# Second reading in transfers of two blocks, and wider row pieces in rows 0 to 2

## What was changed

The blocks of the second reading are loaded two at a time: the host lays each two that follow one another side by side (`pairs`, 16 KB in each partition), and one transfer of 2 MB fills two neighbouring slots. 26 pairs take 52 of the 55 blocks; the last three stay single. In rows 0 to 2 a far piece has 4096 columns in two neighbouring slots, so 4 pieces each instead of 8. The plan gives such a load the two neighbours that come free first, SyncE waits for both slots' users, and the prologue counts a load of two slots as two steps (`at`).

```diff
+WIDE_ROWS = 3
+AGAIN = [(g, c) for g in AGAIN_ROWS for c in range(g + BAND[g] + 1, G)]
+PAIRS = (len(AGAIN) - 3) // 2
 def far_pieces(g):
-    cuts = -(-n // RB)
+    cuts = -(-n // (2 * RB if g < WIDE_ROWS else RB))
 def make_steps():
+                if g < WIDE_ROWS:
+                    ld["second"] = dict(ld, second=None, lead=ld)
...
+    singles = [AGAIN[2 * p] for p in range(PAIRS)] + AGAIN[2 * PAIRS:]
+    for t, (g, c) in enumerate(singles):
+        step = new_step("again", g, c, t)
+        if t < PAIRS:
+            ld, (g, c) = step["load"], AGAIN[2 * t + 1]
+            ld["pair"] = t
+            ld["second"] = dict(ld, g=g, c=c, second=None, lead=ld)
 def make_plan(steps):
-        s = min(free_at, key=lambda q: (free_at[q], q))
+        size, ready = 1.0, free_at
+        if ld["second"] is not None:
+            ready = {q: max(free_at[q], free_at[q + 1]) for q in free_at if q + 1 in free_at}
+            size = 2.0
...
+        s = min(ready, key=lambda q: (ready[q], q))
...
+            other["slot"], other["before"] = s + 1, occupant.get(s + 1)
 def layer_kernel(...):
         def wait_load(eng, ld):
+            if ld["lead"] is not None:
+                ld = ld["lead"]
             eng.wait_ge(slot_in[ld["slot"]], 16 * ld["nth"])
...
                     wait_slot(sp, before)
+                if ld["second"] is not None and ld["second"]["before"] is not None:
+                    wait_slot(sp, ld["second"]["before"])
...
+                elif ld["second"] is not None:
+                    sp.dma_start(pool_t[:, ld["slot"]:ld["slot"] + 2], pairs[ld["pair"]]).then_inc(slot_in[ld["slot"]], 16)
```

More of the change, by code:

```diff
@@ L85, in new_step @@
     def new_step(kind, g, c, t):
-        ld = dict(n=len(steps), kind=kind, g=g, c=c, summed=None, far=None, product=None, split=None)
-        steps.append(dict(n=len(steps), kind=kind, g=g, c=c, t=t, load=ld, block=0, deg=None, closes_row=False))
+        ld = dict(n=len(steps), kind=kind, g=g, c=c, summed=None, far=None, product=None, split=None,
+                  second=None, lead=None)
+        steps.append(dict(n=len(steps), kind=kind, g=g, c=c, t=t, load=ld, at=None, block=0, deg=None, closes_row=False))
         return steps[-1]
@@ L98, in make_steps @@
                 fars += 1
-                step["load"]["piece"], step["load"]["far"] = c, fars
+                ld = step["load"]
+                ld["piece"], ld["far"] = c, fars
+                if g < WIDE_ROWS:
+                    ld["second"] = dict(ld, second=None, lead=ld)
             else:
@@ L112, in make_steps @@
             step["fars"] = fars
[L113 to L120, removed]
+    singles = [AGAIN[2 * p] for p in range(PAIRS)] + AGAIN[2 * PAIRS:]
[5 more added lines that the diff above has]
+            ld["second"] = dict(ld, g=g, c=c, second=None, lead=ld)
         if t == 0:
             step["deg"] = G - 1
+    for half in range(2):
+        new_step("xt", None, None, len(singles) + half)["load"]["half"] = half
     steps[-3]["load"]["split"] = G
+    beats = 0
+    for step in steps:
+        n = 1 if step["load"]["second"] is None else 2
+        step["at"] = range(beats, beats + n)
+        beats += n
     return steps
@@ L214, in make_plan @@
             assert pe_step(float("inf")), ld
-        s = min(free_at, key=lambda q: (free_at[q], q))
+        size, ready = 1.0, free_at
+        if ld["second"] is not None:
+            ready = {q: max(free_at[q], free_at[q + 1]) for q in free_at if q + 1 in free_at}
+            size = 2.0
+            while min(ready.values()) == float("inf"):
+                assert pe_step(float("inf")), ld
+                ready = {q: max(free_at[q], free_at[q + 1]) for q in free_at if q + 1 in free_at}
+        s = min(ready, key=lambda q: (ready[q], q))
         ld["slot"], ld["before"] = s, occupant.get(s)
@@ L218, in make_plan @@
         occupant[s] = ld
-        size = 1.0
+        if ld["second"] is not None:
+            other = ld["second"]
+            other["slot"], other["before"] = s + 1, occupant.get(s + 1)
+            other["nth"] = 0 if other["before"] is None else other["before"]["nth"]
+            occupant[s + 1] = other
         if step["kind"] == "far":
             size = ld["piece"][1] * ld["piece"][3] / (RB * TS)
-        begin = max(now["load"], free_at[s] + TURN)
+        begin = max(now["load"], ready[s] + TURN)
         now["load"] = begin + LOAD * size
@@ L230, in make_plan @@
             free_at[s] = now["act"]
+            if ld["second"] is not None:
+                free_at[s + 1] = now["act"]
         elif step["kind"] == "tile":
@@ L248, in make_plan @@
             enqueue_product(ld, True)
+            if ld["second"] is not None:
+                free_at[s + 1] = float("inf")
+                ld["second"]["sum_end"] = ld["second"]["land"] = ld["land"]
+                enqueue_product(ld["second"], True)
     while waiting:
@@ L307, in make_chains, with layer_kernel @@
     return chains, finals, program
-def layer_kernel(nc, xn_dram, xt, adj, adjt, consts, out):
+def layer_kernel(nc, xn_dram, xt, adj, adjt, pairs, consts, out):
     fp32 = mybir.dt.float32
@@ L405, in piece @@
             k, parts, col, width, at = ld["piece"]
-            return tile(ld).rearrange("p r k -> p (r k)")[:, 0:parts * width].rearrange("p (r k) -> p r k", r=parts)
+            slots = pool_t[:, ld["slot"]:ld["slot"] + (1 if ld["second"] is None else 2)]
+            return slots.rearrange("p s r k -> p (s r k)")[:, 0:parts * width].rearrange("p (r k) -> p r k", r=parts)
         def piece_of(a, ld):
@@ L442, in _ @@
                     wait_slot(sp, before)
-                elif ld["slot"] in X_SLOTS or ld["slot"] == SCRATCH_SLOT:
+                if ld["second"] is not None and ld["second"]["before"] is not None:
+                    wait_slot(sp, ld["second"]["before"])
+                if before is None and ld["slot"] in X_SLOTS or before is None and ld["slot"] == SCRATCH_SLOT:
                     sp.wait_ge(x_ready, CH)
@@ L464, in _ @@
             for step in steps:
[L465 to L468, removed]
+                for n in step["at"]:
+                    t = prologue(n, 1)
+                    if t is not None:
+                        pool.wait_ge(var_ready, t + 1)
+                        nc.gpsimd.tensor_tensor(rstd, var, power[:], ALU.pow).then_inc(rstd_ready, 1)
                 g = step["deg"]
@@ L580, in _ @@
                 if kind in ("product", "part", "deg"):
-                    n = u["load"]["n"] if kind == "product" else row_end[u["g"]]
+                    n = steps[u["load"]["n"] if kind == "product" else row_end[u["g"]]]["at"][-1]
                     while made < 2 * CH and PACE * (made // 2) + 3 + made % 2 <= n:
@@ L609, in _ @@
             for step in steps:
[L610 to L620, removed]
+                for n in step["at"]:
+                    t = prologue(n, 0)
+                    if t is not None:
+                        act.wait_ge(xc_ready, t + 1)
+                        nc.scalar.activation(sq, xc, ACT.Square).then_inc(sq_ready, 1)
+                    t = prologue(n, 3)
+                    if t is not None:
+                        act.wait_ge(ht_tp, t + 1)
+                        if t >= 1:
+                            act.wait_ge(x_mm, t)
+                        nc.scalar.activation(h_t.rearrange("p (q i) -> p i q", i=RB),
+                                             h_tp[:].rearrange("p (i q) -> p i q", i=RB), ACT.Copy).then_inc(ht_ready, 1)
                 if step["kind"] == "far":
@@ L693, in _ @@
                                                            ALU.add, ALU.add).then_inc(deg_ready, 1)
[L694 to L725, removed]
+                for n in step["at"]:
+                    t = prologue(n, 0)
+                    if t is not None:
+                        xs = xn[:, CB * F * t:CB * F * (t + 1)].rearrange("p (b f) -> p b f", f=F)
+                        if t == 0:
+                            dve.wait_ge(x_in, 16)
+                            dve.wait_ge(const_in, 32)
+                        else:
+                            dve.wait_ge(ht_tp, t)
+                        link(nc.vector.tensor_reduce(mean.unsqueeze(2), xs, AX.X, ALU.add))
+                        link(nc.vector.tensor_scalar(mean, mean, 1.0 / F, None, ALU.mult))
+                        nc.vector.tensor_tensor(xc.rearrange("p (i h) f -> p h i f", h=2),
+                                                xs.rearrange("p (h i) f -> p h i f", h=2),
+                                                mean.rearrange("p (h i) -> p h i", h=2).unsqueeze(3).to_broadcast(
+                                                    [P, 2, RB, F]), ALU.subtract).then_inc(xc_ready, 1)
+                    t = prologue(n, 1)
+                    if t is not None:
+                        dve.wait_ge(sq_ready, t + 1)
+                        link(nc.vector.tensor_reduce(var.unsqueeze(2), sq, AX.X, ALU.add))
```

(17 more changed lines are left out.)

## What the kernel has to compute

```python
h = jnp.maximum(_layernorm(x, axis=-1), 0.0)
A = adj + I                                   # A.at[idx, idx].add(1.0)
d = jax.lax.rsqrt(A.sum(axis=1))
X = h @ W + b
out = (d[:, None] * A * d[None, :]) @ X
out = (out - out.mean(0)) * jax.lax.rsqrt(out.var(0) + 1e-5) * gamma + beta
y = x + jax.nn.leaky_relu(out, 0.01)
```

## The kernel as it stood

| | |
|---|---|
| time, median of 3 (lowest to highest) | 812.53 us (812.43 to 812.77) |
| profiled execution: time, span | 810.18 us, 808.4 us |
| TensorE busy, VectorE busy, ScalarE busy | 603.1, 524.6, 137.3 us |
| bytes moved, mean rate | 333.36 MB, 412 GB/s |
| DMA packets, all; under 512 B | 50580; 5472 |
| `adjt` loads of 1024 KB, issue to landing | 239, median 16.4 us |
| `adj` pieces of 1024 KB, issue to landing | 46, median 17.9 us |
| `adj` pieces of 768 KB, issue to landing | 12, median 14.9 us |

### Profiler output for the unedited kernel

The page is one execution under the profiler, slowest core; times in us unless marked ns, Lnnn a source line. Parts: engine busy times, 40 slices in busy tenths (PEclk is TensorE's granted clock), DMA queues, the critical chain, the costliest instruction groups (busy, mean ns, idle before and its releaser), DMA issues.

```text
span 808.4 us, 11695 instructions
## 1 busy us (share of the span) xinstructions
PE 603.1 (75%) x4836; PEld 465.4 (58%) x4836; DVE 524.6 (65%) x550; ACT 137.3 (17%) x181; POOL 62.6 (8%) x62
## 2 busy tenths in 40 slices
PE   0334546656565859598969696989898999999893
PEld 0233334344454748486848585767676676788661
DVE  1793875355465869698979899999999950000213
ACT  3704943433322020201010000000000000000002
POOL 0122010000000000000010100000101011011200
PEclk9999556759595959698969697989897999999997
DMA  9999999999999999999999999999999999999996
GB/s 371 422 420 420 420 420 420 421 419 420 404 414 420 420 416 417 416 413 416 421 415 419 410 413 394 419 416 420 420 421 420 418 419 422 420 420 421 420 421 260
DMA packets 50580, 333.36 MB, mean 412 GB/s; under 512 B 5472, under 2 KB 5728, under 8 KB 14432
## 3 DMA queue, kind: packets, MB, share of 16 engines
q1 hardware_dynamic: 50240, 332.42, 99.6%
q10 hardware_dynamic: 288, 0.20, 0.1%
HBM read 330.50 MB, written 2.10 MB: 411 GB/s over the span
## 4 chain that ended last, share of the span: by engine, by line
issue 37%; DVE 28%; PE 20%; DMA 10%; POOL 4%; ACT 1%; DVEq 0%; ACTq 0%; POOLq 0%; SPq 0%
DVE racc L671 23%; PE acc L519 17%; DMA tiles<-adjt_dram 9%; POOL tiles L468 2%; DMA tiles<-consts_dram 1%; POOL dinv L472 1%; PE dps L546 1%; DVE rs L683 1%; POOL y L476 1%; PE dps L537 1%; DVE tiles L711 1%; DVE tiles L702 1%; DVE tiles L704 0%; PE acc L564 0%; ACT tiles L613 0%
## 5 line engine op out<-in xcount | busy, mean ns | idle before, releaser
L519 PE MATMUL acc<-tiles,y 128*64 128x256 f32 x4096 | 495.2, 403 | 39.5 <-POOL y L476 22.4
L671 DVE TENSOR_TENSOR racc<-racc,tiles 128x1024 f32<-128x1024 f32 x338 | 415.2, 1228 | 53.6 <-DMA tiles<-adjt_dram 32.2
L519 PEld LDWEIGHTS acc<-tiles,y 128*64 128x64 f32 x4096 | 358.6, 146 | 156.7 <-issue 53.8
L628 ACT ACTIVATE tiles<-tiles 128x2048 f32<-128x2048 f32 (+3 forms) x68 | 107.2, 1579 | 244.3 <-DMA tiles<-adj_dram 244.3
L531 PE MATMUL dps<-cst,tiles 128*128 128x1 f32 x256 | 46.3, 311 | 64.8 <-DMA tiles<-adjt_dram 64.7
L531 PEld LDWEIGHTS dps<-cst,tiles 128*128 128x128 f32 x256 | 45.3, 274 | 71.4 <-DMA tiles<-adjt_dram 71.0
L731 DVE TENSOR_TENSOR tiles<-acc,rs 128x256 f32<-128x256 f32 x16 | 6.7, 417 | 107.5 <-PE acc L519 107.5
L472 POOL TENSOR_TENSOR dinv<-deg,power 128x4 f32<-128x4 f32 x16 | 18.4, 1148 | 543.6 <-DVE deg L692 353.4
L537 PE MATMUL dps<-cst,rs 128*128 128x1 f32 x128 | 28.9, 347 | 31.6 <-DVE rs L683 31.6
L666 DVE TENSOR_TENSOR racc<-tiles 128x1024 f32<-128x1024 f32 x16 | 19.6, 1227 | 42.1 <-DMA tiles<-adjt_dram 41.6
L537 PEld LDWEIGHTS dps<-cst,rs 128*128 128x128 f32 x128 | 27.5, 318 | 32.9 <-DVE rs L683 32.9
(11 more groups left out here) (41 smaller groups left out, 149.7 us busy)
## 6 DMA issues: line engine op xcount, KB each, us to landing
tiles<-adjt_dram SPq DMA_DIRECT2D x239, 1024.0 KB, 16.4
tiles<-adj_dram SPq DMA_DIRECT2D x46, 1024.0 KB, 17.9
tiles<-adjt_dram SPq DMA_DIRECT2D x34, 512.0 KB, 16.9
tiles<-adj_dram SPq DMA_DIRECT2D x12, 768.0 KB, 14.9
tiles<-xn_dram SPq DMA_DIRECT2D x1, 2048.0 KB, 7.9
tiles<-xt_dram SPq DMA_DIRECT2D x2, 1024.0 KB, 24.6
out_dram<-tiles SPq DMA_DIRECT2D x4, 256.0 KB, 2.6
out_dram<-tiles SPq DMA_DIRECT2D x2, 512.0 KB, 2.7
```

Source lines behind the costliest of these rows:

```text
L519: mm = nc.tensor.matmul(row[F * h:F * (h + 1), :], y[:, RB * u["c"] + k, :], tile(ld)[:, k, HALF * h:HALF * (h + 1)], start=opens and k == ...
L628: last = nc.scalar.activation(piece(ld)[:, r], piece(ld)[:, r], ACT.Copy, accum_out=farpart[:, g % 2, k + r, at:at + 1])
L671: nc.vector.tensor_tensor(racc[:], racc[:], tile(ld)[:, 2 * a:2 * a + 2], ALU.add).then_inc(summed, 1)
```

## Measured

| | before | after |
|---|---|---|
| time, median (lowest to highest), 6 runs each | 812.62 us (810.17 to 813.14) | 820.32 us (818.57 to 823.79) |
| profiled execution: time, span | 810.18, 808.4 us | 819.25, 817.5 us |

What follows compares the result with a forecast made beforehand. The prediction took the one-queue stream of loads to bound the kernel; from 812.62 us, 38 merged transfers would save 1.1 us, up to about 3, with most slot waits hidden, giving 811.0 us, range 807.5 to 815.0.

Steps and rivals of the forecast that it cites:

- the stream of loads bounds the kernel: Whole kernel: all loads move through one queue at 419 GB/s, so whatever shortens that stream shortens the kernel.
- larger transfers save a fixed part: Second reading and rows 0 to 2: 38 merged transfers save 0.03 us each, 1.1 us, up to about 3.
- The step that failed: Loading queue: most waits for two neighbouring slots stay hidden, with some 16 us of loads queued ahead; no cost given.
- strongest way to the other side: Loading queue: neighbours free far apart, three more holes of 1.4 us, about 816 us; chance of slower overall 0.23.
- the end behind the last landing hardly moves: End of kernel: the last three blocks stay single, so the end after the last landing moves a few tenths at most.

## Review

### Why the prediction was wrong

It forecast 811.0 us; the kernel took 820.3, 1% more than the 812.6 of the kernel before.

- That the stream of loads bounds the kernel was right. From 72 to 144 us the stream ran at 354 GB/s instead of 420, a loss of 11.3 us, and the second reading won 1.8 us; the profiled execution grew by 9.1 us, and nothing was made up for later.
- That larger transfers save a fixed part was right for the pairs of the second reading, but the term was too small: it was put at 0.03 us per transfer saved, and the measured rate rose from 420 to 426 GB/s, 2.097 MB x (1/420 - 1/426) = 0.07 us per pair. With the pairs alone, and the row pieces as before, the kernel took 811.1 us where the kernel before took 812.2 on that chip (ratio 0.9978, 0.9960 to 0.9996): that half of the change came out near the forecast.
- The step that failed: the prediction took the waits for slots to stay hidden behind some 16 us of loads in the queue, and argued it for the second reading alone. It counted the wide pieces of rows 0 to 2 among the transfers saved and put every other cost of them at nothing. They act where slots are short: near the start the queue of loads stops twice, at the first load whose slot is held by a block that waits for row 0's degree (its row sums), and again at the first that waits for row 1's. In the kernel before, the second stop lasts 18.5 us and just fits behind the loads in flight: the rate from 115 to 130 us, around it, is 415 GB/s. In the kernel after it is 252 GB/s there, and 300 from 82 to 100 us, around the first stop.
- **The main cause** is the wide row pieces, by two ways of about equal size. First, wide pieces in row 0 make the prologue (layer norm and `h @ W`) 4.7 us late, and the degrees behind it: 2.5 us because its constants land later, 1.3 because its squares queue on ScalarE behind operations of 3.6 us, and 0.9 in a step of GpSimd that takes 2.54 instead of 1.64 us. With wide pieces in row 0 alone the kernel took 815.15 us, with the slots of the kernel before, against 811.1 with none (ratios 1.0034 and 0.9978). With ScalarE's sums split in two the ratio was 1.0012, and with a narrow first piece as well, which brought the constants back on time, 0.9992. Second, wide pieces in rows 1 and 2 change which slots the plan hands out: two blocks that were issued ahead of a stop are now the one that stops and one behind it, so the stop meets a shorter queue. With wide pieces in rows 1 and 2 alone, and the prologue on time, the kernel took 816.6 us (1.0045). With five slots set by hand, so that these blocks come ahead of the stops again, the full change took 815.3 us (1.0041 instead of 1.0099). Each against the pairs alone, 1.0034 / 0.9978 is 0.56% and 1.0045 / 0.9978 is 0.67%; together they make up the 1.2% of the full change (1.0099 / 0.9978). The stream's losses from 72 to 144 us add up in the same way: beyond those of the pairs alone, 5.0 us for wide row 0, 5.5 for wide rows 1 and 2, and 10.3 for both.
- The holes themselves don't add up place by place. Either way alone empties the queue only at the second stop (5.2 and 6.1 us lost from 115 to 130 us); both together lose 6.0 us there and 5.1 at the first stop. With the slots set by hand 4.2 us of loss stay at the first stop and 1.2 at the second. That a loss at the first stop spares some at the second, since it delays the loads behind it, fits these numbers and was not tried by itself.
- The prediction's strongest way to the other side was that two neighbouring slots come free so far apart that the queue runs dry, in three small holes of 1.4 us each, for 816 us. Such waits do come, but in row 2 and not in the second reading, which gained: with the slots set by hand the first wide piece of row 2 waits until 87.4 us for a piece that holds both its slots, where in the kernel before a narrow piece took a single slot at 74.2. The price was too low: there were two holes, of 5 and 6 us.
- That the end behind the last landing hardly moves was right: 12.9 us from the last product to the end, 12.8 before.

### What to carry to other kernels

Before widening a transfer, ask what else has its grain: the operation that consumes it, whatever waits behind that operation in the same engine's order, and the buffers that it takes and frees at once. A queue that looks full on average can be within a microsecond of running dry at one wait (here a degree 1.4 us later already cost 1.1 us). Find the longest wait of the loading queue, see what is still in flight there, and price a change by what it does to that one place. A plan made from modelled times picks buffers by small differences; a block that inherits a buffer from late work can stop all loads behind it.

### What the runs showed of the hardware

A transfer of 96 KB on one queue landed 10.4 us after its issue beside a stream of 8 KB packets and 12.7 to 12.9 us beside one of 16 KB packets on another queue, though in the kernels before and after the streams move 419 GB/s or more there (5 to 20 us). Four kernels show the one and four the other; making only the first load of row 0 narrow brought 12.9 back to 10.4. The profile has 38 transfers and 5472 packets fewer after the change, 144 for each, and 16 of these are under 512 B (608 / 38); so a transfer has one packet for each of 128 partitions, 8 on each of the 16 DMA engines if they share evenly. An 8 KB packet takes 2.49 / 8 = 0.31 us of an engine, a 16 KB packet 4.93 / 8 = 0.62. If each small packet waits for one large one, the shift is 8 x 0.31 = 2.5 us, an estimate from these rows that meets the measured 2.3 to 2.5. If the small transfer as a whole waits for one large transfer, the shift is 4.93 - 2.49 = 2.4 us, which meets it as well; no run here tells the two apart.

The Trainium skill, DMA: Bandwidth & Descriptors, section "Queues, rings and completion order", says that a DMA engine serves its queues in turn and changes over at the end of a packet, which it puts at typically 9 to 17 descriptors. The traces agree with turns between the queues, by the shift of 2.3 to 2.5 us; they don't show how long a turn is.

Runs of 16 KB per partition in transfers of 2 MB move 425 to 426 GB/s in the second reading, runs of 8 KB in 1 MB 420.

In all eight traces GpSimd's 128x8 step of the third part of the prologue takes 1.64 us where VectorE's block sum begins 0.2 us behind it (three kernels), and 2.54 to 2.70 where it begins up to 0.2 us ahead of it (five).
